# A Hyena block with a block-sparse MLP: part of one short convolution given to ScalarE and GpSimd, a two-row output bias, and a changed order of work

### Which function is being tuned?

```python
x = x + hyena(layernorm(x))
x = x + ffn(layernorm(x))

# hyena(u)
up = einsum('bld,de->ble', u, in_w) + in_b            # 512 -> 1536
uc = causal_conv3_per_channel(up, short_w) + short_b  # 3 taps, each channel on its own
x0, x1, v = split(uc)
h = sin(freq*(z@w1+b1)); h = sin(freq*(h@w2+b2)); h = sin(freq*(h@w3+b3))
k = ((h @ wo) * decay(t)).T
vx = v * x1
y = irfft(rfft(vx, 2L) * rfft(k, 2L))[..., :L]
return ((y + vx*filt_bias) * x0).T @ out_w + out_b

# ffn(x): router picks 4 of 16 blocks for each position
prob = softmax(x @ router_w.T + router_b); mask = top4(prob)
h = relu(where(mask, x @ w1b.T + b1b, 0))             # 16 blocks of 128
return (h where mask) @ w2b.T + b2
```

### What does the change do?

- The taps of x0's first block (projection block 8 in order) are no longer added by VectorE: ScalarE writes the two products by the taps (`write_taps`), and GpSimd adds them beside the first two products of spectra.
- The short convolution of x0's third block moves from VectorE's work between the gates to a place before `multiply(4)`; `low_y(1)` moves ahead of it.
- `out_b` is loaded into two partitions; its fp16 high and low parts stand in two rows, so that one matmul adds what took two, and the first four biases are issued before TensorE waits for the first gate.
- The copies that fill the first transform matrices come before the split of the last third of in_w on ScalarE; the load of that third waits for the transform matrices.
- `high_y(5)` comes ahead of `take_iv(1)`; in the forward butterfly the pause for `multiply(0)` comes two operations sooner; `short_conv(3)` and `product(1)` change places around the filter's taps and first butterfly.

```diff
--- before.py
+++ after.py
@@ -146,24 +146,24 @@
         rb = sb("rb", KS + 14 * K + 512, [P, NTT * NE], F32)
         restart = sb("restart", KS + 14 * K + 768, [P, NTT * NE], F32)
         b2 = sb("b2", IM + 2 * K, [P, D], F32)
-        out_b = nyq_k[64:65, :]
+        out_b = nyq_k[64:66, :]
 
         small = END
         tables = {}
-        for name, n in (("consts", P + 5 * NJ + 4), ("t1_scale", NJ), ("t1_bias", NJ), ("f_bias", 3), ("spare", 1), ("stats", NT * 6), ("meanvar", NT * 2), ("rstd", NT), ("shift", NT),
+        for name, n in (("consts", P + 5 * NJ + 4), ("t1_scale", NJ), ("t1_bias", NJ), ("f_bias", 3), ("spare", 1), ("ob_row", 1), ("ob_sign", 1), ("stats", NT * 6), ("meanvar", NT * 2), ("rstd", NT), ("shift", NT),
                         ("newton", NT), ("stats2", NT * 6), ("meanvar2", NT * 2), ("rstd2", NT),
                         ("newton2", NT), ("one", 1), ("minus_half", NT), ("lg", 64), ("top8", 32), ("above", 64),
                         ("equal", 64), ("n_above", 4), ("rank", 64), ("pick0", 64), ("pick1", 64), ("b1", NE)):
             tables[name] = sb(name, small, [P, n], F32)
             if name == "lg":
-                ob_hi = sb("ob_hi", small, [P, D], F16)[64:65, :]
+                ob_hi = sb("ob_hi", small, [P, D], F16)[64:66, :]
             small += -(-4 * n // 32) * 32
 
 
         up = [sb(f"up{i}", R56 + 16 * K + 4 * K * i, [P, L], F32) for i in range(2)]
         up_x0 = [sb(f"up_x0{i}", INW + (4, 8, 16, 20)[i] * K, [P, L], F32) for i in range(NG)]
         ones16 = sb("ones16", small, [P, P], F16)
-        ones, ob_lo = ones16[64:65, :], sb("ob_lo", KH + 32 * K, [P, D], F16)[64:65, :]
+        ones, ob_both = ones16[64:66, :], sb("ob_both", KH + 32 * K, [P, D], F16)[64:66, :]
         small += 2 * P
         assert small <= 224 * K, small
 
@@ -199,14 +199,14 @@
         f_mm, f_dve, f_sin, k_mm, k_tap, k_fb = (sem(n) for n in ("f_mm", "f_dve", "f_sin", "k_mm", "k_tap", "k_fb"))
         up_mm, up_ev, cv_1, cv_2, vx_p, vx_t, xs_ev = (sem(n) for n in ("up_mm", "up_ev", "cv_1", "cv_2", "vx_p", "vx_t",
                                                                       "xs_ev"))
-        bf_d = sem("bf_d")
+        bf_d, tap_w, tap_s = sem("bf_d"), sem("tap_w"), sem("tap_s")
         fw_mm, k_ev, kn_d = sem("fw_mm"), sem("k_ev"), sem("kn_d")
         pt_1, pt_d, py_d, beside = (sem(n) for n in ("pt_1", "pt_d", "py_d", "beside"))
         y_h, y_l, inv_set = sem("y_h"), sem("y_l"), sem("inv_set")
         iv_mm, iv_ev, ib_d = (sem(n) for n in ("iv_mm", "iv_ev", "ib_d"))
         g_d = sem("g_d")
         w_in = [sem(f"w_in{i}") for i in range(NST)]
-        ow_in, one_set, ob_h, ob_l = (sem(n) for n in ("ow_in", "one_set", "ob_h", "ob_l"))
+        ow_in, one_set, ob_h, ob_l, ob_rows = (sem(n) for n in ("ow_in", "one_set", "ob_h", "ob_l", "ob_rows"))
         w_h, w_l = sem("w_h"), sem("w_l")
         b1_in, b1_s, sm_in, rw_h, rw_l, w_s = (sem(n) for n in ("b1_in", "b1_s", "sm_in", "rw_h", "rw_l", "w_s"))
         xr_in = [sem(f"xr_in{t}") for t in range(NT)]
@@ -225,9 +225,15 @@
         TAPS = (0, 4, 1, 5, 2, 6, 3, 7)
         TAP_BANK = (0, 1, 7, 6)
 
+        ON_POOL = 8
+
         def prod(i):
 
             return prods[i % 4]
+
+        def convs_to(s):
+
+            return s + (s < ON_POOL)
 
         def up_of(s):
             return up_x0[s - NJ + NG] if s >= NJ - NG else up[s % 2]
@@ -292,7 +298,8 @@
         def wait_piece_room(eng, i):
 
             if i == 0:
-                eng.wait_ge(cv_2, NJ)
+                eng.wait_ge(cv_2, NJ - 1)
+                eng.wait_ge(tap_s, 2)
                 eng.wait_ge(up_mm, NJ)
                 eng.wait_ge(iv_mm, 3 * GH)
             if i == 1:
@@ -345,8 +352,9 @@
             load_inw(1, 0, 4)
             for j in (0, 4, 2, 6):
                 load_decay(j)
-            sp.dma_start(out_b, a["out_b"].unsqueeze(0)).then_inc(ob_in, 16)
+            sp.dma_start(out_b, a["out_b"].partition_broadcast(2)).then_inc(ob_in, 16)
             sp.wait_ge(k_tap, NT)
+            sp.wait_ge(fwd_in, 16 * 2 * len(FWD_CUTS))
             load_inw(0, 0, 4)
             for i, n in enumerate(("inv_hi", "inv_lo")):
                 sp.dma_start(inv_hl[:, i, 4:NMAT, :], a[n][:, 4:NMAT, :]).then_inc(inv_in, 16)
@@ -576,8 +584,7 @@
 
             def out_bias(n):
 
-                mm(bank(OP_BANK[n]), ones, ob_hi, start=True, stop=False)
-                mm(bank(OP_BANK[n]), ones, ob_lo, start=False, stop=False)
+                mm(bank(OP_BANK[n]), ones, ob_both, start=True, stop=False)
 
             def out_gate(n, g):
 
@@ -651,12 +658,15 @@
             pe.wait_ge(ob_l, 1)
             pe.wait_ge(one_set, 1)
             pe.wait_ge(ow_in, 16)
+            for n in range(NTT):
+                out_bias(n)
             pe.wait_ge(g_d, 1)
             for n in range(NT):
                 if n == NTT:
                     pe.wait_ge(iv_ev, 2 * NG)
                     pe.wait_ge(up_ev, NJ)
-                out_bias(n)
+                if n >= NTT:
+                    out_bias(n)
                 out_gate(n, 0)
             pe.wait_ge(g_d, 2)
             for n in range(NT):
@@ -749,6 +759,14 @@
                     acc = (acc_x1, acc_v)[j // NG - 1][g % 2][:, :]
                 fn(acc, src, ACT.Identity, bias=t1_bias[:, j:j + 1], scale=t1_scale[:, j:j + 1]).then_inc(up_ev, 1)
 
+            def write_taps(s):
+                j = ORDER[s]
+                act.wait_ge(up_ev, s + 1)
+                act.wait_ge(cv_2, 7)
+                fn(up[0][:, :], up_of(s)[:, :], ACT.Copy, scale=short_w[:, 3 * j + 1:3 * j + 2]).then_inc(tap_w, 1)
+                act.wait_ge(tap_w, 1)
+                fn(up_of(s)[:, :], up_of(s)[:, :], ACT.Copy, scale=short_w[:, 3 * j:3 * j + 1]).then_inc(tap_w, 1)
+
             def take_vx(h, r):
                 act.wait_ge(vx_t, 2 * h + r + 1)
                 act.wait_ge(bf_d, butterfly_at("k", h) + ND)
@@ -827,14 +845,17 @@
             sine(2)
             for s in range(3, 6):
                 evacuate(s)
-            split_last_inw()
-            act.wait_ge(ob_in, 16)
-            fn(ob_hi, out_b, ACT.Copy, scale=SW).then_inc(ob_h, 1)
             act.wait_ge(fwd_in, 16 * 2 * len(FWD_CUTS))
             fn(fwd[:, 0:4:2, 64:P], fwd[:, 1:4:2, 64:P], ACT.Copy).then_inc(fwd_set, 1)
             fn(fwd[:, 1:4:2, 0:64], fwd[:, 0:4:2, 0:64], ACT.Copy).then_inc(fwd_set, 1)
             act.wait_ge(fwd_set, 2)
             fn(fwd[:, 1:4:2, 64:P], fwd[:, 1:4:2, 64:P], ACT.Copy, scale=-1.0).then_inc(fwd_set, 1)
+            split_last_inw()
+            act.wait_ge(ob_in, 16)
+            act.wait_ge(ob_rows, 4)
+            fn(ob_hi, out_b, ACT.Copy, scale=SW).then_inc(ob_h, 1)
+            act.wait_ge(ob_h, 1)
+            fn(out_b, out_b, ACT.Copy, scale=tables["ob_row"][64:66, :]).then_inc(ob_h, 1)
             take_k(0, 0)
             evacuate(6)
             take_k(0, 1)
@@ -845,6 +866,7 @@
                 take_vx(0, r)
             for s in (8, 9):
                 evacuate(s)
+            write_taps(ON_POOL)
             negate_inverse()
             for p in range(2):
                 take_k(1, p)
@@ -859,8 +881,8 @@
             high_y(3)
             take_iv(0)
             high_y(4)
+            high_y(5)
             take_iv(1)
-            high_y(5)
             high_y(6)
             take_iv(2)
             high_y(7)
@@ -916,6 +938,11 @@
             tt, stt = v.tensor_tensor, v.scalar_tensor_tensor
 
             v.memset(one[:, :], 1.0).then_inc(one_d, 1)
+            for table, last in (("ob_row", SW), ("ob_sign", -1.0)):
+                v.memset(tables[table][64:66, :], last).then_inc(ob_rows, 1)
+            dve.wait_ge(ob_rows, 2)
+            for table, first in (("ob_row", 0.0), ("ob_sign", 1.0)):
+                v.memset(tables[table][64:65, :], first).then_inc(ob_rows, 1)
 
             def aggregate(tiles, st, mv, s_st, s_ag):
                 dve.wait_ge(s_st, tiles.stop)
@@ -1007,7 +1034,7 @@
                 dve.wait_ge(up_ev, s + 1)
                 stt(acc[:, 1:], up_of(s)[:, 0:L - 1], short_w[:, 3 * j + 1:3 * j + 2], acc[:, 1:], ALU.mult, ALU.add) \
                     .then_inc(cv_1, 1)
-                dve.wait_ge(cv_1, s + 1)
+                dve.wait_ge(cv_1, convs_to(s))
                 stt(acc[:, 2:], up_of(s)[:, 0:L - 2], short_w[:, 3 * j:3 * j + 1], acc[:, 2:], ALU.mult, ALU.add) \
                     .then_inc(cv_2, 1)
 
@@ -1065,10 +1092,10 @@
                 done(tt(zf[:, 4, :], a0, n2, ALU.subtract))
                 after(10)
                 done(stt(zf[:, 2:4, :], zf[:, 6:8, :], C2, b0m2, ALU.mult, ALU.add))
+                if pauses[0] is not None:
+                    pauses[0]()
                 for i, f in enumerate((1, 5)):
                     done(stt(to[:, FREQ.index(f), :, :], odd[:, i, :, :], C1, ends[:, i, :, :], ALU.mult, ALU.add))
-                if pauses[0] is not None:
-                    pauses[0]()
                 after(13)
```

(32 more changed lines are left out.)

### What does the profiler show before the change?

One profiled execution on the slowest core, in us unless ns is written; L12 is line 12 of the kernel. 1 busy time (PEld: TensorE's weight loads), 2 busy tenths in 40 slices (PEclk: granted clock), 3 DMA queues, 4 the chain that ended last, 5 costly groups with the idle time before them and its releaser, 6 DMA issues.

```text
span 387.1 us, 5938 instructions; the slowest of 8 cores (385.5 to 387.1 us)
## 1 busy us (share of the span) xinstructions
PE 365.1 (94%) x1876; PEld 206.5 (53%) x1876; DVE 316.1 (82%) x509; ACT 156.0 (40%) x189; POOL 67.9 (18%) x54
## 2 busy tenths in 40 slices
PE   2589999999999999999998999999999999999994
PEld 0466344784887688862345644444454444444441
DVE  2889789999999899899978998788786666666667
ACT  2548626363630323622075466766622222222220
POOL 1110110000000555000045447455400000000000
PEclk9999999999999999999999999999999999999999
DMA  7993349100000005008512413320000200000002
GB/s 179 297 296 66 86 86 253 57 0 2 0 1 2 0 0 153 13 2 224 191 60 78 139 55 110 110 88 23 0 3 2 108 0 2 1 2 0 1 2 109
DMA packets 17097, 27.09 MB, mean 70 GB/s; under 512 B 3109, under 2 KB 8357, under 8 KB 16810
## 3 DMA queue, kind: packets, MB, share of 16 engines
q1 hardware_dynamic: 16130, 23.30, 20.0%
q0 software_dynamic: 640, 3.28, 4.0%
q10 hardware_dynamic: 296, 0.12, 0.2%
HBM read 22.96 MB, written 2.10 MB: 65 GB/s over the span
## 4 chain that ended last, share of the span: by engine, by line
PE 68%; DVE 18%; issue 7%; DMA 2%; ACT 2%; POOL 1%; DVEq 1%; SPq 0%; ACTq 0%; POOLq 0%
PE ps L396 17%; PE ps L397 17%; PE ps L398 17%; PE ps L472 7%; PE ps L585 5%; DMA x_sb<-in_x 2%; DVE xres L1397 2%; POOL rstd L1480 1%; PE ps L599 1%; PE ps L446 1%; DVE stats L945 1%; ACT y_parts L770 1%; DVE t_m L1050 1%; DVE xres L1325 1%; DVE t_m L1051 1%
## 5 line engine op out<-in xcount | busy, mean ns | idle before, releaser
L1397 DVE SCALAR_TENSOR_TENSOR xres<-ps,pick,xres 128x512 f32<-128x512 f32 x128 | 86.9, 742 | 0.3 <-DVE rstd L940 0.3
L885 ACT ACTIVATE relu<-ps,b 128x512 f32<-128x512 f32 x32 | 22.0, 687 | 91.6 <-PE ps L398 91.6
L472 PE MATMUL ps<-z,fwd 128*128 128x256 f32 x256 | 56.5, 380 | 1.1 <-DVE prod L1110 0.9
L1383 DVE TENSOR_TENSOR hid_lo<-relu,hid_hi 128x512 f16<-128x512 f32 x32 | 24.0, 751 | 40.6 <-ACT hid_hi L888 40.6
L472 PEld LDWEIGHTS ps<-z,fwd 128*128 128x128 f32 x256 | 48.3, 190 | 8.9 <-issue 2.2
L396 PE MATMUL ps<-ht_hi,w_hi 128*128 128x512 f16 (+1 forms) x136 | 49.8, 366 | 0.1
L398 PE MATMUL ps<-ht_hi,w_lo 128*128 128x512 f16 (+1 forms) x136 | 49.8, 366 | 0.0
L397 PE MATMUL ps<-ht_lo,w_hi 128*128 128x512 f16 (+1 forms) x136 | 49.8, 366 | 0.0
L396 PE MATMUL ps<-w_hi,hid_hi 128*128 128x512 f16 x128 | 48.5, 379 | 0.1
L398 PE MATMUL ps<-w_hi,hid_lo 128*128 128x512 f16 x128 | 48.5, 379 | 0.0
L397 PE MATMUL ps<-w_lo,hid_hi 128*128 128x512 f16 x128 | 48.5, 379 | 0.0
(11 more groups left out here) (181 smaller groups left out, 570.7 us busy)
## 6 DMA issues: line engine op xcount, KB each, us to landing
wst<-in_w1t SPq DMA_DIRECT2D x8, 512.0 KB, 3.4
wst<-in_w2t SPq DMA_DIRECT2D x8, 512.0 KB, 3.8
x_sb<-in_x SPq DMA_DIRECT2D x8, 256.0 KB, 8.0
inw_f<-in_in_w SPq DMA_DIRECT2D x2, 1024.0 KB, 10.7
decay<-in_decay SPq DMA_DIRECT2D x4, 512.0 KB, 15.6
xres<-in_x SPq DMA_DIRECT2D x8, 256.0 KB, 9.2
out<-xres SPq DMA_DIRECT2D x8, 256.0 KB, 2.3
inw_f<-in_in_w SPq DMA_DIRECT2D x2, 512.0 KB, 9.5
```

Of the source, the lines that this page charges most:

```text
L472: last = mm(o, fwd[:, at, :], z[Z_OF[kind, h]][:, pos, src, :], start=src == 0, stop=src == 1)
L885: fn(relu[n % 2][:, :], bank(B_HID[n % 3]), ACT.Relu, bias=b1[:, n % NE:n % NE + 1]).then_inc(h_r, 1)
L1383: tt(hid_lo[n % NHB][:, :], relu[n % 2][:, :], hid_hi[n % NHB][:, :], ALU.subtract).then_inc(h_l, 1)
L1397: stt(x1, out_bank(n, t), pick[m][:, t * NE + e:t * NE + e + 1], x1, ALU.mult, ALU.add).then_inc(o_d, 1)
```

### What were the times without the change?

| | before |
|---|---|
| median of 3 runs (lowest to highest) | 388.26 us (387.98 to 388.35) |
| the profiled execution's own time | 388.67 us |
| its span, slowest core | 387.1 us |
| PE busy | 365.1 us (94%) |
| DVE busy | 316.1 us (82%) |
| ACT busy | 156.0 us (40%) |
| POOL busy | 67.9 us (18%) |
| granted TensorE clock, cores | 0.997 to 0.999 |
| waits of PE for x0's gates, for a product of spectra, for xn of layernorm 2 | 0.4, 0.9, 1.0 us |

### Did it help?

About level: a run takes 0.41% less time than it did.

| | before | changed |
|---|---|---|
| median (lowest to highest), 5 runs each | 388.26 us (387.98 to 388.50) | 386.60 us (386.30 to 387.04) |
| ratio, 95% interval | | 0.9959 (0.9949 to 0.9969) |
| span of the profiled execution, slowest core | 387.1 us | 385.1 us |
| PE busy | 365.1 us | 362.5 us |
| DVE busy | 316.1 us | 314.0 us |

The kernel is 1.66 us faster, about half of the 3.0 us that were forecast, inside the range.

What follows compares the result with a forecast made beforehand. TensorE was taken to bound the kernel: 2.8 + 0.9 = 3.7 us less bias work behind the first gate, net 3.2, capped by VectorE near 3.0, upstream nearly nothing. Forecast 385.3 us (384.0 to 387.0).

Steps and rivals of the forecast that it cites:

- Both engines have to be relieved: Between the gates: TensorE bounds, but VectorE has to follow; its last gate must come sooner, from 196.57 to 193.9.
- What the bias costs TensorE: Behind the first gate: a pair of biases costs about 0.71 us; 3.7 us less there, 0.9 moved ahead, net 3.2 us.
- The cap of 3.0 us behind the first gate: VectorE's last gate at 193.9, wanted by TensorE at about the same time, caps the gain near 3.0 us.
- The sooner product removes a wait of 0.94 us: Upstream of the gates: the product of spectra that starts sooner removes TensorE's wait of 0.94 us.
- The later product in the second half costs about as much: Product at 137.93 stands behind one more subtraction of about 1.2 us; TensorE waits about 0.94 us for its bank.
- The third block's convolution ahead of the first gate: Taking its two operations of 1.28 us (2.7 with their gap) from between the gates brings the last gate to 193.9.
- The feared late load: Last third of in_w, loaded after the transform matrices, blocks ScalarE, then VectorE; TensorE waits 4 us or more: about 389.5 us.
- What the prediction left at nothing: Upstream of the first gate: nearly no change expected; with both waits there saved, the gain would be 4 us.
- the sooner high part of y: Upstream on VectorE: it leaves VectorE about as early as TensorE's inverse transform allows, so nearly nothing.

### Why the prediction had the direction right and the gain too large

The main cause of the outcome: between the first gate and the first residual TensorE and VectorE were equally long in the kernel before, and the change shortens both at once. That stretch went from 24.62 to 22.02 us, a gain of 2.60 us. In exchange the stretch ahead of it, from the start of the second half's forward transform to the first gate, grew from 39.60 to 40.58 us: VectorE does one more subtraction ahead of a product of spectra whose bank TensorE wants, and TensorE waits 1.27 us. What lies ahead of that forward transform, from the last transposes of the first layernorm's output on, stayed the same within 0.03 us (106.53 and 106.50 us). 2.60 - 0.98 + 0.03 = 1.65 us, against 1.66 us measured (388.26 to 386.60 us). The forecast was 3.0 us: 0.4 us of the difference lie behind the first gate, 0.95 us ahead of it.

- **Both engines have to be relieved: right.** The prediction held that less bias work on TensorE pays only if VectorE's last gate comes sooner too. With the old bias in the changed kernel the stretch is 24.62 us again and the time 388.6 us. With the new bias and the sooner fill in the kernel before, it is 24.54 us, with 2.5 us of waits for gates. With both, TensorE waits 0.16 us. Neither part alone is worth more than 0.1 us there.
- **What the bias costs TensorE: nearly right.** The prediction took 0.71 us for a pair of biases in each round and 0.9 us for four biases in a row, and 3.2 us less work behind the first gate. Four in a row took 0.96 us in the changed kernel, and TensorE reached its long run of gate products 10.01 us behind the first gate instead of 13.01 us: 3.0 us. A matmul with two rows takes 0.38 us in the trace and one with a single row 0.37 to 0.38 us, so the second row is free. By the Trainium skill, "TensorE: Matmul & The Clock Gate", section "Step-by-step: what each phase is for", the number of rows doesn't enter the time of loading the weights; the trace agrees, with 0.09 us for 1x128 and for 2x128 weights in fp16.
- **The cap of 3.0 us behind the first gate: mis-sized by 0.4 us.** The prediction's own terms were 3.2 us for TensorE and 2.7 us for VectorE, and the smaller one is the cap; 3.0 us lies between them. VectorE's last gate ended 2.53 us sooner behind the first gate (20.60 instead of 23.13 us), and the first residual followed it by 1.42 instead of 1.49 us: together 2.60 us.
- **The sooner product removes a wait of 0.94 us: the step that failed.** In the changed kernel seven cores still wait 0.55 us, now for the second product, and the stretch that holds this wait is no shorter than before (106.50 against 106.53 us). With the first product put back where it was, that stretch took 106.22 us and the kernel 386.1 us: the sooner product by itself costs 0.3 us, since VectorE then waits 0.58 us for TensorE's transform ahead of it and the second product comes later. The 0.94 us that the prediction set against the cost of the next step never came. That the stretch is not longer than before is due to another part of the change, which pays back the 0.40 us that the new bias costs there and the sooner product's 0.28 us; probably it is the changed order of VectorE's work at the filter's last taps, where a wait of 0.74 us is gone, but no run isolates it.
- **The later product in the second half costs about as much: right.** The subtraction of 1.2 us ahead of it was to bring about 0.94 us back. The product starts 5.23 instead of 4.09 us behind the start of the forward transform, TensorE's inverse transform starts 1.08 us later, and the first gate 0.98 us later.
- **The third block's convolution ahead of the first gate: by the traces not what costs there.** In the kernel before VectorE does two convolutions and one subtraction in that place and TensorE doesn't wait; the change puts this convolution where the one given to GpSimd stood and adds a subtraction. With the convolution back between the gates and the subtraction behind the product the stretch ahead of the first gate was 39.52 us, VectorE idled 2.50 us ahead of the product, and the time was 387.8 us. With the convolution behind both products and the subtraction between them, TensorE's wait vanished and VectorE idled the same 2.50 us, but then became the limit: 41.11 us and 386.7 us.
- **The feared late load: bit on one core, and little.** The split of in_w's last third began at 70.59 on the slowest core of the profiled execution; VectorE waited 1.2 us behind it, and the work up to the second half's forward transform took 107.06 instead of 106.50 us, 0.56 us more, where 4 us and more of waiting were named as the way to a slower kernel. On the other seven cores it began by 68.77, and neither they nor any of the 38 cores read in the experiments with the same order of loads lost that time.
- **What the prediction left at nothing: the new bias costs 0.40 us ahead of all this.** With the new bias alone in the kernel before, that same stretch took 106.93 instead of 106.53 us and the time was 388.7 us (388.0 to 389.4 by its interval). The late fill of the transform matrices, for which TensorE waited up to 1.67 us there, is not the reason: with the sooner fill it took 106.93 us too. Only two of 8 cores lost more by the late fill (0.26 and 0.62 us).

Not tried was the changed kernel with the subtraction alone back behind the first of the two products, and the convolution left ahead of it. VectorE's work ahead of that product would then be that of the kernel before. From the stretch of 39.60 us there and 40.58 us here, an estimate of what it gives back is 1.0 us, and from the run with the first product put back another 0.3 us. No run isolates the sooner high part of y either, which the prediction took to be worth nothing.

### What carries over to other kernels?

Where two engines reach the end of a stretch together, count the gain of a change as the smaller of the two reliefs, and test each alone: here each gave at most 0.1 us and both 2.6 us. When work moves into a place ahead of something that another engine wants, compare the whole list of what stands there before and after: here the convolution fitted and one subtraction of 1.1 us did not. And a wait that becomes shorter isn't yet a gain: put two fixed events around it in the same trace and see whether the stretch between them shrank. Here the wait went from 0.9 to 0.55 us and the stretch kept its length.

### What did the runs show of the hardware that was not expected?

GpSimd's two additions of 128x1023 and 128x1022 fp32 differ although their size doesn't. POOL's timeline in the changed kernel:

```profile
117.38 2.47 POOL L1536 TENSOR_TENSOR x<-x,up 128x1023 f32<-128x1023 f32 x1 [57.51 <-DVEq L1130]
120.68 3.46 POOL L1536 TENSOR_TENSOR x<-x,up_x 128x1022 f32<-128x1022 f32 x1 [0.83 <-DVEq L1130]
```

They took 2.35 and 3.24 us on the other seven cores. The first ran beside a product that VectorE reads from PSUM and SBUF; the second ran for its first microsecond and a half beside butterfly operations with both inputs in SBUF. With the first product put back, the second addition had such an operation beside it for only 0.6 us and ran beside the second product otherwise; it took 2.49 us, and the first, which now began beside such an operation, 2.75 us. VectorE's products were not slowed (2.35 us against 2.33 us before). By the Trainium skill, "GPSIMD Engine Reference", section "Key points", GpSimd shares its SBUF interfaces with VectorE and contends with VectorE instructions that have two SBUF inputs; the two traces agree in the direction, with 3.46 against 2.49 us; the spans on POOL are rough, and no run measures the contention by itself. It cost no time here, since GpSimd's next work waited for the butterfly in any case (idle 2.04 us).
